# The first mixture of experts as gathered tiles, with the last layer's stores and the second attention's sums reordered

### What does this kernel compute?

```python
x = x + _L0_attn_ref(_layernorm(x), ...)
x = x + _L0_ffn_ref(_layernorm(x), ...)      # the stage whose method changes
x = x + _L1_attn_ref(_layernorm(x), ...)
x = x + _L1_ffn_ref(_layernorm(x), ...)
# first mixture
top_vals, top_idx = top_k(x_flat @ w_router, 2)
w_tok = scatter(softmax(top_vals), top_idx)          # N x 8, two entries a row
h = square(relu(einsum('nc,ecd->ned', x_flat, w_fc)))
out = einsum('nec,ne->nc', einsum('ned,edc->nec', h, w_proj), w_tok)
# second mixture: sum over its 16 experts of combine[:, e] * ((silu(x @ w1[e]) * (x @ w3[e])) @ w2[e])
```

### Which lines change?

`moe0_phase` is gone. The first mixture now goes through the same `route_phase` and `experts_phase` as the second, with 2 x 16 + 8 = 40 tiles of 128 gathered rows. `combine_phase` becomes the end of `experts_phase`. The layer norm ahead of a mixture keeps all four batches of normalized rows and issues the rows' stores before the loads of the weights. In the router the first four gathers are issued as soon as the table is there, and half of the subtractions that split the up weights go to GpSimd. In the second attention the negated peak comes out of the reduction, the weighted sum of a head takes two passes in place of three (high and low values side by side in one stationary operand), the output bank is emptied every 4 heads in place of every 8, and the projection is made in two groups.

```diff
 def layernorm_phase(...):
-        places = 2
+        places = 2 if rows_dram is None else BATCH
...
                     sp.dma_start(rows_dram[b * SEQ:(b + 1) * SEQ, :].rearrange("(t p) d -> p t d", p=P),
-                                 xn[:, b % places, :, :]).then_inc(rows_stored[b % places], 16)
+                                 xn[:, b % places, :, :]).then_inc(rows_stored, 16)
+            if late_loads:
+                late_loads(sp)
+            if rows_dram is not None:
+                sp.wait_ge(rows_stored, 16 * BATCH)
...
-                    if rows_dram is not None:
-                        act.wait_ge(rows_stored[b % places], 16 * (b // places))
 def route_phase(...):           # GpSimd
+            for n, (high, low) in enumerate(pieces[:EARLY]):
+                pool.wait_ge(up_done, n + 1)
+                pool.tensor_tensor(low, f32(low), f32(high), ALU.subtract).then_inc(up_split, 1)
+            pool.wait_ge(places_ready, 1)
+            for n in range(RING):
+                to.gather(pool, n, rows_dram)
 def experts_phase(...):         # SyncE, then the end of VectorE's program
+            for i in range(RING):
+                sp.wait_ge(stored[i], 16 * STEPS)
+            for b in range(BATCH):
+                for j in range(2):
+                    at = j * TOKENS + b * SEQ
+                    sp.dma_start(picked[:, b, j, :, :], outs_dram[at:at + SEQ, :]...).then_inc(picked_loaded[b], 16)
 def attention1_phase(...):      # TensorE, VectorE
-                return split_matmul(pe, out_bank[:, k * P:], both(placed, slice(None), slice(at, at + P)),
-                                    both(pT[w % 2], slice(None), slice(KEY_AT[k], KEY_AT[k] + (BT - k) * P)),
-                                    w == 0 and k == 0, w == HALF - 1 and k == BT - 1)
+                pe.matmul(out_bank[:, k * P:], both_parts[:, at:at + P], high, start=w % GROUP == 0 and k == 0, stop=False)
+                return pe.matmul(out_bank[:, k * P:], high_part[:, at:at + P], low, start=False,
+                                 stop=w % GROUP == GROUP - 1 and k == BT - 1)
...
-                    last = dve.reduce_max(peak[:, u % 4, c:c + 1], score_bank[bank][:, col:col + (i + 1) * P], AX.X)
-                last.then_inc(peaks, 1)
-                dve.wait_ge(peaks, 3 * g + bank + 1)
-                lo, hi = STATS_OF_BANK[bank]
-                dve.tensor_scalar(shift[:, u % 4, lo:hi], peak[:, u % 4, lo:hi], -SCALE1, None, ALU.mult).then_inc(shift_ready, 1)
+                    last = dve.reduce_max(shift[:, u % 4, c:c + 1], score_bank[bank][:, col:col + (i + 1) * P], AX.X, negate=True)
+                last.then_inc(shift_ready, 1)
 def two_layers(...):
-            layernorm_phase(nc, "ln1", ln_signals, 1, x_sb, ident, xnT)
-            moe0_phase(nc, x_sb, xnT, ident, w_router, w_fc, w_proj)
+            layernorm_phase(nc, "ln1", ln_signals, 1, x_sb, ident, xnT, rows_dram=rows_dram,
+                            loads=lambda sp: loads.start_router(sp, w_router), late_loads=lambda sp: loads.start(sp, (w_fc,), w_proj))
+            route_phase(nc, mix, loads, up[0], up_split, xnT, ident, to, rows_dram)
+            experts_phase(nc, mix, loads, up, up_split, held_in(xnT, DM), to, rows_dram, outs_dram, ident, x_sb)
```

More of the change, by code:

```diff
@@ L134, with layernorm_phase @@
 LN_CHAIN = 2 * TILES + BATCH
-def layernorm_phase(nc, tag, signals, call, x_sb, ident, xnT, rows_dram=None, loads=None, x_loaded=None):
+def layernorm_phase(nc, tag, signals, call, x_sb, ident, xnT, rows_dram=None, loads=None, late_loads=None, x_loaded=None):
     with ExitStack() as ctx:
@@ L148, in layernorm_phase @@
         offset = m.sb("offset", [P, TILES])
-        places = 2
+        places = 2 if rows_dram is None else BATCH
         xn = m.sb("xn", [P, places, BT, DM])
-        rows_stored = [m.sem(f"rows_stored{i}") for i in range(places)] if rows_dram is not None else None
+        rows_stored = m.sem("rows_stored") if rows_dram is not None else None
         turned = [m.ps(f"turned{i}") for i in range(4)]
@@ L1117 @@
-class Stacks:
-    def __init__(self, m, parts_dram):
-        self.parts_dram = parts_dram
-        self.qs = m.sb("qs", [P, 2 * HALF * SEQ], BF16)
-        self.ks = m.sb("ks", [P, 2 * HALF * SEQ], BF16)
-        self.first_loaded = m.sem("first_stacks_loaded")
-        self.loaded = m.sem("stacks_loaded")
-    def load(self, queue, s, loaded):
-        for which, stack in enumerate((self.qs, self.ks)):
-            for row, product in enumerate(PRODUCTS):
-                src = self.parts_dram[which, product[which]].rearrange("b (f h d) t -> d (b f) h t", f=2, d=DH1)
-                out = stack[row * DH1:(row + 1) * DH1, bass.ds((s % 2) * (HALF * SEQ), HALF * SEQ)]
-                queue.dma_start(out.rearrange("p (a h t) -> p a h t", a=1, h=HALF), src[:, bass.ds(s, 1), :, :]).then_inc(loaded, 16)
@@ L1547, with __call__, __init__ @@
-E1, DF1 = 16, 176
+E1, DF1 = 16, 176
+class Signals:
+    def __init__(self, m):
+        self.m, self.made = m, {}
+    def __call__(self, name):
+        if name not in self.made:
+            self.made[name] = self.m.sem(name)
+        return self.made[name]
 class Mixture:
-    def __init__(self, tag, experts, up, hidden, top_of_all):
+    def __init__(self, tag, sem, experts, up, hidden, top_of_all):
+        self.sem = sem
         self.tag, self.experts, self.up, self.hidden, self.top_of_all = tag, experts, up, hidden, top_of_all
@@ L1566, with held_in @@
 NOWHERE = 2 * TOKENS + P
+def held_in(pair, width):
+    return [x[:, :, :].rearrange("p k t -> p (k t)").rearrange("p (e n) -> p e n", n=width) for x in pair]
 def past(s, n):
@@ L1600, in down_pieces @@
             for k, rows in enumerate(self.mix.hidden_rows):
-                yield high[rows, e:e + CUT, k], self.down[rows, e:e + CUT, k]
+                yield high[k][rows, e:e + CUT], self.down[rows, e:e + CUT, k]
 class Dispatch:
@@ L1611, in __init__, with gather, route_phase @@
         self.put_at = m.sb("put_at", [P, mix.slot_tiles], mybir.dt.uint32)
-def route_phase(nc, mix, loads, up_high, up_split, xnT, ident, to):
+        self.rows = m.sb("rows", [P, RING, DM])
+        self.loaded = [mix.own(f"rows_loaded{i}") for i in range(RING)]
+    def gather(self, pool, s, rows_dram):
+        pool.indirect_dma_start(self.rows[:, s % RING, :], None, rows_dram[:, :],
+                                bass.IndirectOffsetOnAxis(ap=self.gather_at[:, s:s + 1], axis=0)).then_inc(self.loaded[s % RING], 16)
+def route_phase(nc, mix, loads, up_high, up_split, xnT, ident, to, rows_dram):
     EX, SLOTS = mix.experts, mix.slot_tiles
@@ L1727, in high_pieces @@
                     act.copy(high, f32(low)).then_inc(up_done, 1)
-            act.wait_ge(loads.up_loaded, loads.up_count)
-            high_pieces(pieces[:EARLY])
             for b in range(BATCH):
@@ L1736, in _ @@
             act.wait_ge(shifted, 1)
-            act.activation(probs[:, :, :], probs[:, :, :], ACT.Exp).then_inc(exp_ready, 1)
-            high_pieces(pieces[EARLY:])
+            powers = probs[:, :, :] if mix.top_of_all else stat[:, 0, :]
+            act.activation(powers, powers, ACT.Exp).then_inc(exp_ready, 1)
+            act.wait_ge(loads.up_loaded, loads.up_count)
+            high_pieces(pieces[:EARLY])
             act.wait_ge(tile_marked, 1)
@@ L1794, in _ @@
             dve.tensor_tensor(hits_bf[:, :], hit[:, 0, :], hit[:, 1, :], ALU.add).then_inc(hits_ready, 1)
-            mine(dve.tensor_tensor(stat[:, 0, :], top[:, :, 0], top[:, :, 1], ALU.add))
-            mine(dve.reciprocal(stat[:, 1, :], stat[:, 0, :]))
-            for j in range(2):
-                dve.tensor_tensor(to.share[:, j, :], top[:, :, j], stat[:, 1, :], ALU.mult)
+            if mix.top_of_all:
+                mine(dve.tensor_tensor(stat[:, 0, :], top[:, :, 0], top[:, :, 1], ALU.add))
+                mine(dve.reciprocal(stat[:, 1, :], stat[:, 0, :]))
+                for j in range(2):
+                    dve.tensor_tensor(to.share[:, j, :], top[:, :, j], stat[:, 1, :], ALU.mult)
+            else:
+                dve.tensor_tensor(stat[:, 0, :], top[:, :, 1], top[:, :, 0], ALU.subtract).then_inc(shifted, 1)
+                dve.wait_ge(exp_ready, 1)
+                mine(dve.tensor_scalar(stat[:, 1, :], stat[:, 0, :], 1.0, None, ALU.add))
+                mine(dve.reciprocal(to.share[:, 0, :], stat[:, 1, :]))
+                dve.tensor_tensor(to.share[:, 1, :], stat[:, 0, :], to.share[:, 0, :], ALU.mult)
             dve.wait_ge(counted, 1)
@@ L1854, in experts_phase @@
         m = Memory(nc, ctx, mix.tag + "e")
-        down = (down_high, loads.down)
-        rows = m.sb("rows", [P, RING, DM])
+        rows, loaded = to.rows, to.loaded
+        picked_cols = BATCH * 2 * BT * DM
+        if mix.experts * DK * UP >= picked_cols:
+            picked = f32(loads.up[:, :, :, :]).rearrange("p e k n -> p (e k n)")[:, 0:picked_cols]
+        else:
+            picked = m.sb("picked", [P, picked_cols])[:, :]
```

(203 more changed lines are left out.)

954 lines of the change are left out of this document (327 added, 627 removed).

### Where does the old version spend its time?

The page is one execution under the profiler, slowest core; times in us unless marked ns, Lnnn a source line. Parts: engine busy times, 40 slices in busy tenths (PEclk is TensorE's granted clock), DMA queues, the critical chain, the costliest instruction groups (busy, mean ns, idle before and its releaser), DMA issues. The chain is left out here.

```text
span 1616.5 us, 29673 instructions
## 1 busy us (share of the span) xinstructions
PE 1373.0 (85%) x9235; PEld 1214.9 (75%) x9267; DVE 1088.5 (67%) x2906; ACT 893.3 (55%) x2258; POOL 570.9 (35%) x801
## 2 busy tenths in 40 slices
PE   3899999999999999996799995688998996318991
PEld 2799989898999999895599995567777775117881
DVE  6676767676776767676455555589999896385443
ACT  5455555565655556555344445577777774335550
POOL 4121323223232322231356650354444441006771
PEclk8899999999999999998799997889999998558996
DMA  3000000000000000000100000765434403602335
GB/s 128 13 8 1 21 1 19 0 19 0 19 0 19 0 0 19 0 1 1 53 14 27 13 0 27 219 78 69 52 52 52 52 0 92 175 3 85 101 104 176
DMA packets 62926, 69.38 MB, mean 43 GB/s; under 512 B 5601, under 2 KB 58001, under 8 KB 62865
## 3 DMA queue, kind: packets, MB, share of 16 engines
q1 hardware_dynamic: 57488, 53.93, 15.2%
q0 software_dynamic: 5376, 14.69, 2.9%
HBM read 51.82 MB, written 16.78 MB: 42 GB/s over the span
## 5 line engine op out<-in xcount | busy, mean ns | idle before, releaser
L454 POOL TENSOR_TENSOR l0a_probs<-l0a_probs,a_inverse 128x128 f32<-128x128 f32 x64 | 25.7, 402 | 512.1 <-DVE a_inverse L761 512.1
L663 ACT ACTIVATE l0a_probs<-a_score,a_shift 128x128 f32<-128x128 f32 (+3 forms) x256 | 134.2, 527 | 70.0 <-DVE a_shift L756 64.0
L1403 ACT ACTIVATE a_probs<-a_score,a_shift 128x128 f32<-128x128 f32 (+3 forms) x256 | 134.5, 528 | 53.6 <-DVE a_shift L1472 53.6
L751 DVE CUSTOM_DVE_ANT_0 a_score<-a_score,l0c_causal_row 128x128 f32<-128x128 f32 (+3 forms) x256 | 123.4, 503 | 4.2 <-PE a_score L51 1.7
L1483 DVE TENSOR_TENSOR a_pT_lo<-a_turn,a_pT_hi 128x384 fp32r<-128x384 f32 (+1 forms) x192 | 111.9, 594 | 18.0 <-ACT a_pT_hi L1414 17.0
L769 DVE TENSOR_TENSOR a_pT_lo<-a_turn,a_pT_hi 128x384 fp32r<-128x384 f32 (+1 forms) x192 | 114.9, 599 | 13.4 <-ACT a_pT_hi L673 11.8
L1468 DVE TENSOR_REDUCE a_peak<-a_score 128x1 f32<-128x128 f32 (+3 forms) x256 | 118.8, 485 | 4.3 <-PE a_score L1317 4.3
L673 ACT CAST a_pT_hi<-a_turn 128x384 fp32r<-128x384 f32 (+1 forms) x192 | 97.4, 511 | 42.2 <-PE a_turn L544 41.3
L1302 POOL TENSOR_SCALAR a_probs<-a_probs,a_inverse 128x256 f32<-128x256 f32 (+2 forms) x192 | 110.3, 592 | 0.0
L456 POOL TENSOR_SCALAR l0a_probs<-l0a_probs,a_inverse 128x256 f32<-128x256 f32 (+2 forms) x192 | 109.9, 590 | 0.0
L917 POOL TENSOR_TENSOR m_hT_lo<-m_square,m_hT_hi 128x512 fp32r<-128x512 f32 x64 | 81.5, 1296 | 74.4 <-ACT m_hT_hi L1013 74.4
(11 more groups left out here) (301 smaller groups left out, 5062.7 us busy)
## 6 DMA issues: line engine op xcount, KB each, us to landing
l_qs<-qk_parts SPq DMA_DIRECT2D x56, 128.0 KB, 4.7
l_ks<-qk_parts SPq DMA_DIRECT2D x56, 128.0 KB, 8.6
qk_parts<-p_parts SPq DMA_DIRECT2D x16, 384.0 KB, 2.6
l1f_up_lo<-in_L_ffn_w_dram SPq DMA_DIRECT2D x4, 1408.0 KB, 11.4
l1mc_picked<-choice_outs SPq DMA_DIRECT2D x8, 512.0 KB, 7.3
all_x<-in_L_attn_x_dram SPq DMA_DIRECT2D x4, 512.0 KB, 5.7
l0a_w_raw<-in_L_attn_Wk_dram SPq DMA_DIRECT2D x8, 256.0 KB, 2.7
l0a_w_raw<-in_L_attn_Wv_dram SPq DMA_DIRECT2D x8, 256.0 KB, 3.3
```

The costliest lines, as they stand in the source:

```text
L663: last = act.activation(probs[u % 2][:, TRI[i]:TRI[i] + (i + 1) * P], score_bank[bank][:, col:col + (i + 1) * P], ACT.Exp, bias=shift[:, u ...
L751: last = dve.tensor_tensor_reduce(out=rows, in0=rows, in1=causal_row[:, SEQ - (i + 1) * P:], scale=1.0, scalar=LOWEST, op0=ALU.add, op1=AL ...
L1403: last = act.activation(probs[u % 4][:, TRI[i]:TRI[i] + (i + 1) * P], score_bank[bank][:, col:col + (i + 1) * P], ACT.Exp, bias=shift[:, u ...
```

### What were the times without the change?

| what | us |
|---|---|
| median of three runs (lowest to highest) | 1620.81 (1619.07 to 1621.74) |
| the profiled execution, its own time | 1618.24 |
| its span | 1616.5 |
| busy in the span: TensorE matmul, VectorE, ScalarE, GpSimd | 1373.0, 1088.5, 893.3, 570.9 |
| 800 to 960, the first mixture (160 us): TensorE busy | 160.0 |
| 1080 to 1100, the second attention (20 us): VectorE, TensorE busy | 18.90, 18.60 |
| 1360 to 1400, the last layer norm (40 us): TensorE busy | 5.87 |
| 1480 to 1500, the second mixture (20 us): TensorE, GpSimd busy | 20.00, 15.35 |

### What happened to the run time?

Run time went down by 2.6%.

The changed kernel takes 1577.47 us (median of four runs, 1576.19 to 1578.06) against 1620.07 us of the kernel before on the same chip. The ratio is 0.9735 with an interval of 0.9718 to 0.9752, so it is faster by 42.6 us, a little over half of the 70 us that were forecast.

A forecast was written before the change was run, and what follows sets the result against it. TensorE was taken to bound the dense first mixture, TensorE and VectorE both over 90% busy in the second attention. Savings of about 30, 27 and 13 us sum to 70, giving 1550 us, range 1522 to 1583.

The forecast's parts named there:

- the 70 us that were forecast: Whole kernel: summed saving of about 30 us in the first mixture, 27 in the second attention, 13 in the last layer.
- as was forecast (2.55): First mixture: GpSimd needs about 2.55 us for each tile's gather and put, more than TensorE will need.
- The first mixture's term: Sparse path in place of the dense first mixture: 173 us in place of 201, about 30 us saved.
- The step that failed: Second attention: less VectorE and TensorE work, partly given back by bank emptying and doubled projection; 27 us saved.
- give some back: Second attention: output bank emptied twice as often and doubled projection return part of the saving; no separate size given.
- In the last layer 13 us were forecast: Last layer norm's block ends near 1395 us instead of 1405, plus about 3 us at the end: 13 us saved.
- The two terms that missed: Second attention, 27 us saved, and last layer norm with the end, 13 us saved.

### Why was the prediction half right?

**The main cause of the outcome is the sparse first mixture.** With the dense mixture and its layer norm put back alone the kernel took 1602.2 us (1598.8 to 1607.1) against 1577.5 us: 24.8 of the 42.6 us. In the traces the layer norm and the mixture went from 221.6 to 193.6 us. The kernel before had TensorE busy without a pause there, with each of 8 experts applied to 16 tiles of 128 tokens, 128 in all; now there are 40 tiles. GpSimd's gather and put for each, 0.97 to 0.99 us and 0.30 us of issue each, set a period of 2.57 us, as was forecast (2.55), and TensorE is busy 17.8 of 20 us.

**The first mixture's term held, by parts that cancelled.** The forecast was 30 us: a lead (what comes ahead of the first product) of 43, tiles of 102, reads and sums of 28 us in place of 201 us of dense work, which as written makes 28 us and not 30. Measured were 50.1, 100.1 and 21.5 us in place of about 202, so 30.5 us; that the sum came out so near is luck. The layer norm ahead of it, which now also stores its rows and issues the weights' loads, became 2.6 us longer (19.3 to 21.9), which was not in the sum.

**The step that failed is the second attention: 27 us forecast, 9.7 us measured.** The mechanism was right. The multiplication behind the peak and a third of the weighted sums went, and a plain head takes about 3.5 us in place of 3.9 to 4.2. The term that was mis-sized is what the output bank, emptied every 4 heads, and the doubled projection give back: "give some back" stood in for a number. With the bank emptied once for 8 heads and one projection, as before, and the two passes of the weighted sums kept (a kernel that adds heads 0 to 3 and 4 to 7 into each other and leaves out half of the projection), the kernel took 1553.2 us in place of 1577.5, so the second emptying and the second projection group cost 24.3 us. Its attention took 281.0 us, 32.8 less than before, so a forecast of 27 left about 6 us for them. With half of the projection left out alone the kernel took 1562.9 us: 14.6 us are the projection's, the other 9.7 us the emptying's. Both stand in TensorE's program between the transposes of two heads, so that ScalarE, VectorE and GpSimd wait for the next transposes; the loss is paid in the time of all engines, and the busy shares (TensorE 83, VectorE 84, ScalarE 79% from 1060 to 1300 us) do not show it. What each of the two savings is worth by itself, and whether two passes are worth an emptying every 4 heads, stays open: no run puts either back alone.

**In the last layer 13 us were forecast, 5.1 us came.** The layer norm shrank by 8.9 us (forecast 10), since its block lasts until SyncE has issued the weights' loads: VectorE idles 16.6 us there. The end, where SyncE itself waits for the puts and then reads, gave 7.8 us, not 3: the first read is issued 2.5 us after the last put in place of 10.8. But the router grew by 10.9 us, a term that the sum put at nothing. Half of the subtractions that split the up weights went to GpSimd, and a cast and two comparisons of VectorE beside them last 3.64 and 6.61 us, against 0.18 and 0.76 us without them. With these subtractions back on VectorE the kernel took 1563.4 us, 14.1 us less: about 10 us in the last router (66.4 to 56.2 us) and 4 in the first (50.1 to 46). These 4 us are also the larger part of the 7 us by which the first mixture's lead was underestimated.

The Trainium skill (SBUF — State Buffer, section "Who interferes with whom") states that VectorE and GpSimd share a pair of ports that the one that comes first holds for its whole instruction while the other is blocked, that a VectorE instruction with two inputs in SBUF contends with a GpSimd instruction that reads SBUF, and that a cast can contend too. By that rule the cast would end with the first of GpSimd's two subtractions and the first comparison with the second; the trace agrees: the subtractions end at 1381.6 and 1387.7 us, the cast at 1381.7 and the first comparison at 1388.0, the second comparison takes 0.41 us, and the searches of 0.17 us that ran beside GpSimd up to 1378 kept their length.

**Not foreseen and not tried:** the projection stage ahead of the second attention became 3.1 us longer (68.9 to 72.0). Four further runs, which leave that stage as the change has it, took 69.6 to 71.1 us for it, so part of the 3.1 us is spread between executions; the cause of the rest is open. In the second attention GpSimd's first memset starts 3.4 us after the other engines (1024.41 against 1021.04 us; before, both at about 1047.1), behind the clearing of the semaphores that both mixtures share; that this is the clearing is argued from the program's order only. The delay is passed on: GpSimd's first multiplication of a head comes 10.7 us after the stage's start in place of 7.2, so 3.5 of the 17 us that the second attention fell short by are lost there.

The two terms that missed, by 17 and 8 us, and the projection stage's 3 us make up the 27 us between 1550 and 1577.5 to within a microsecond or two; the range of 1522 to 1583 held the time.

### What carries over to other kernels?

When a change takes work off two busy engines and adds serial points (another emptying of a bank, another projection), price the serial points by what every engine waits for there, and multiply by how often they come: here 2.7 us for 8 heads, seven times over, and 4.3 us behind the last head ate 23 us of the stage. Work that is moved to a free engine is not free where it reads the same memory beside a chain of small instructions; put it where the other engine has none of that kind. A gather and a put for each tile put a floor under the tile that arithmetic does not lower; read it from an existing sparse stage before a dense one is replaced.

### What did the runs show of the hardware that was not expected?

A VectorE multiplication of 64 elements took 4.45 us beside a GpSimd subtraction of 4.49 us, and 0.23 us without it: it ends within 0.1 us of the other instruction and is held for the whole of it, not slowed in proportion. In the last router a cast that began 2.5 us into a GpSimd subtraction likewise ended within 0.1 us of it, and VectorE's index searches beside the same subtraction kept their 0.17 us.

A gather of 128 rows of 1 KB occupies GpSimd 0.97 us and a put 0.99 us, in both mixtures alike, although their arithmetic differs; between two of them are 0.30 us. In the stretch from 859 to 874 us of the first mixture that is the whole of the tile's period.
